# Input tiles, rows of experts 1 to 7, merged tiles and whole numbers turned by transposing DMA transfers instead of TensorE, and three pairs of banks for the experts' outputs

## Chip, cores and metric

One core of a Trainium2 chip runs the whole program in one launch. The metric is the device time in microseconds (us), the median of several runs.

## What is computed

The reference is four layers on 1250 nodes with 1024 features and 20000 edges, each with a layer norm ahead of it and a residual sum behind it:

```python
x = x + _L0_gnn_ref(_layernorm(x), edge_index, L0_gnn_W, L0_gnn_b)
x = x + _L0_ffn_ref(_layernorm(x)[None], L0_ffn_gate_w, L0_ffn_w1, L0_ffn_b1, L0_ffn_w2, L0_ffn_b2)[0]
x = x + _L1_gnn_ref(_layernorm(x), src, dst, L1_gnn_W_self0, L1_gnn_W_neigh0, ..., L1_gnn_b1)
x = x + _L1_ffn_ref(_layernorm(x)[None], L1_ffn_w_gate, L1_ffn_w_up, L1_ffn_w_down)[0]
```

The first is a linear layer and a sum over neighbours with both degrees' inverse roots. The second is a mixture of 8 experts with two of them for each row (`h = gelu(x w1 + b1)`, `y = h w2 + b2`, weighted by the softmax of the gate). The third is two layers of self product plus mean over neighbours times a matrix, with a relu between. The fourth rounds each row to whole numbers of at most 127 and its weights to -1, 0 and 1, and computes `(silu(gate) * up)` and a product down, rounded again ahead of it.

## The kernel before

TensorE contracts over partitions, so every activation that it multiplies by a weight is needed with its features on partitions. The rows come out of the norms with nodes on partitions, so each tile of 128 rows is turned first. Products that need float32's accuracy are made of float16 pairs: a high and a low half of each operand, three matmuls for each product (high by high, high by low, low by high). The 1250 rows are 10 tiles (`NT`); the last has 98 rows.

Every engine has one hand-written program in three parts, one behind the other (`front`, `experts`, `tail`), joined by semaphores. An engine works in the order written, and so does a queue of transfers: SP issues most loads, ACT (ScalarE) some loads and stores, POOL (GpSimd) the indirect ones.

`front`: DVE (VectorE) makes one-hot rows of the edges' ends (`edge`, `edge_more`), and TensorE multiplies them into a matrix of edge counts, tile by tile (`count`, `count_more`), which it flips (`flips`). Beside that, for tile t, ACT norms the rows and writes the high half (`norm`), DVE the low half (`split`), into one buffer `n16`; TensorE turns both (`turn`, line 535, 16 transposes) into two PSUM banks `x_ps`, and ACT copies them to `xT` (`put`, line 422). `linear(t)` (line 587, 48 matmuls in four pieces of 12) follows a tile later. Then come the product with the counts (line 633), the gate and the routing, whose own transposes (`turn_hi`, `turn_lo`) the change leaves alone. SP also fills the table `xs` of the experts' rows with zeros, three transfers of 3.5 MB, early in `front`.

`experts`: the rows lie in `xs` in DRAM, 336 for an expert, each as 1024 high and 1024 low halves (4 KB). ACT loads an expert's rows into `g_row` in units of 128, 128 and 80 rows (`rows_in`, line 1223), an expert and more ahead; TensorE turns a unit (`turn`, line 1317, 16 transposes) just before it multiplies the former expert's unit by its second weights; ACT and DVE copy the two halves out of PSUM (`put`, lines 1208 and 1387). `first` (line 1334) is 96 matmuls of 336 columns in four products, each left by ACT (`hidden`: gelu, then the high half) and DVE (low half). `second` (line 1349) is 24 matmuls for each unit into a pair of banks `y_ps`; there are two pairs, and unit m waits until DVE has left unit m-2 (`leave`, line 1402). Two more banks hold what is turned. Weights stream in by SP through four slots, one split by ACT (line 1203) and DVE (line 1382) for each 512 KB, eight for an expert.

`tail`: POOL fetches results, DVE merges them into X, and the merged tile goes the same way: `norm` on ACT (lines 1689 and 1695), low half on DVE (line 1971), `turn` on TensorE (line 1794), two copies by ACT (`put`, line 1700) to `XT`, then `first` (line 1807, 48 matmuls). TensorE turns tile j+1 in the middle of the products of tile j. ACT leaves the products with `first_hi` (line 1708). Eight feature blocks follow (lines 1834 and 1844), then the second layer (line 1852). The last loop (n = 0 to 11) has for each tile n the self product (line 1882, 48 matmuls) and the neighbours' (line 1901, 40), the gate and up products of tile n-1 (line 1921, 16) and the product down of tile n-2 (line 1930, 8). The whole numbers `whole` (DVE, line 2062) are turned by 8 transposes (line 1891) and copied by ACT (line 1774), those of the hidden layer `gq` (DVE, line 2052) by 4 (line 1909) and copied (line 1781).

## Time and profile before

| | |
|---|---|
| median of 3 runs (lowest to highest) | 1272.5 us (1272.08 to 1273.69) |
| the profiled execution's own time | 1272.79 us |
| its span, first to last instruction | 1271.1 us |
| TensorE busy | 1193.1 us, 94% of the span |
| VectorE, ScalarE, GpSimd busy | 670.8, 427.2, 148.2 us |
| moved by DMA | 159.05 MB, mean 125 GB/s |

The times are of whole executions; the span lies inside one of them and is 1.7 us shorter. Busy times are unions of records and overlap between engines, so they do not add up to the span.

### The profile page before, as it was taken

To read this page: it belongs to the slowest core of one execution; us is meant where nothing else is said; L and a number is where in the kernel's file an instruction comes from. 1 tells how busy PE (TensorE), PEld (TensorE's weight loads), DVE (VectorE), ACT (ScalarE), POOL (GpSimd) and SP (SyncE) were. 2 spreads that over 40 slices of the span, in tenths; PEclk is the share of its full clock that TensorE was granted. 3 is DMA by queue.
4 is the path that set the end of the run, shared out by engine and by line. 5 is a ranking of instruction groups with operands and counts; after the bars stand their busy time and mean duration, and the time that the engine had idled before them with its cause. 6 is when DMAs were issued, how large, how long until landed. Compare 5 with 4: busy or idle time off the path is not lost.

```text
span 1271.1 us, 18190 instructions
## 1 busy us (share of the span) xinstructions
PE 1193.1 (94%) x7204; PEld 636.9 (50%) x7204; DVE 670.8 (53%) x1342; ACT 427.2 (34%) x547; POOL 148.2 (12%) x235
## 2 busy tenths in 40 slices
PE   3899999995999999997999999999999999999993
PEld 2455554553666666673444555555444444444441
DVE  7888885876555555566652432231344343444343
ACT  4355455543544444453453113222212011111110
POOL 3000000243000000004331000000000121112100
PEclk9999999997999999999899999999999999999996
DMA  9600013255987777666542112411122200011001
GB/s 365 273 31 30 22 35 131 82 228 206 319 292 235 241 237 237 208 218 207 197 137 74 52 34 68 132 67 37 63 100 84 100 1 34 34 51 50 34 17 46
DMA packets 53227, 159.05 MB, mean 125 GB/s; under 512 B 6122, under 2 KB 6506, under 8 KB 53136
## 3 DMA queue, kind: packets, MB, share of 16 engines
q1 hardware_dynamic: 35760, 94.17, 21.3%
q0 software_dynamic: 9024, 33.56, 7.6%
q10 hardware_dynamic: 8352, 30.09, 6.9%
q8 instruction: 60, 0.98, 0.3%
q14 instruction: 31, 0.25, 0.1%
HBM read 109.68 MB, written 48.11 MB: 124 GB/s over the span
## 4 chain that ended last, share of the span: by engine, by line
PE 68%; DMA 2%; DVE 2%; ACT 1%; issue 1%; POOL 1%; ACTq 0%; DVEq 0%; SPq 0%; POOLq 0%
PE ps_t L1852 8%; PE ps_e L1349 8%; PE ps_t L1882 8%; PE ps_t L1834 8%; PE ps_t L1807 8%; PE ps_e L1334 8%; PE ps_t L1901 7%; PE ps_t L1844 7%; PE ps_t L1921 3%; PE ps_e L1317 2%; PE ps_t L1930 2%; DMA BIG<-results,slot_i 1%; DMA results<-BIG 1%; PE ps_t L1794 1%; PE ps_t L1891 0%
## 5 line engine op out<-in xcount | busy, mean ns | idle before, releaser
L1349 PE MATMUL ps_e<-BIG 128*128 128x512 f16 (+1 forms) x576 | 128.1, 379 | 0.0
L587 PE MATMUL ps_l<-BIG 128*128 128x512 f16 x480 | 113.6, 387 | 6.2 <-DVE BIG L741 3.9
L1382 DVE SCALAR_TENSOR_TENSOR BIG<-BIG 128x1024 f16<-128x1024 f32 x68 | 82.3, 1224 | 64.1 <-ACT BIG L1203 63.4
L1807 PE MATMUL ps_t<-BIG 128*128 128x512 f16 x480 | 108.1, 386 | 6.9 <-ACT BIG L1700 6.9
L1334 PE MATMUL ps_e<-BIG 128*128 128x336 f16 (+2 forms) x864 | 111.3, 290 | 1.5 <-ACT BIG L1208 1.0
L1882 PE MATMUL ps_t<-BIG,X 128*128 128x512 f16 x480 | 105.2, 379 | 0.0
L1852 PE MATMUL ps_t<-BIG,X 128*128 128x512 f16 x480 | 103.9, 379 | 0.0
L1834 PE MATMUL ps_t<-BIG 128*128 128x512 f16 (+2 forms) x576 | 103.0, 340 | 0.0
L1334 PEld LDWEIGHTS ps_e<-BIG 128*128 128x128 f16 x864 | 79.7, 98 | 33.0 <-ACT BIG L1208 1.2
L633 PE MATMUL ps_l<-BIG 128*128 128x512 f16 x400 | 88.4, 379 | 0.9 <-DVE BIG L914 0.9
L1349 PEld LDWEIGHTS ps_e<-BIG 128*128 128x128 f16 (+1 forms) x576 | 58.9, 104 | 59.1
L1901 PE MATMUL ps_t<-BIG,B 128*128 128x512 f16 x400 | 88.0, 379 | 0.0
L1844 PE MATMUL ps_t<-B,X 128*128 128x512 f16 (+2 forms) x480 | 86.1, 340 | 0.0
L1203 ACT ACTIVATE BIG<-BIG 128x1024 f16<-128x1024 f32 x68 | 70.2, 1047 | 28.3 <-DVE BIG L1402 19.8
L1807 PEld LDWEIGHTS ps_t<-BIG 128*128 128x128 f16 x480 | 47.1, 99 | 63.8 <-issue 8.7
L1834 PEld LDWEIGHTS ps_t<-BIG 128*128 128x128 f16 x576 | 56.2, 98 | 45.7
L1882 PEld LDWEIGHTS ps_t<-BIG,X 128*128 128x128 f16 x480 | 47.0, 98 | 56.6
L1852 PEld LDWEIGHTS ps_t<-BIG,X 128*128 128x128 f16 x480 | 47.0, 98 | 56.3
L587 PEld LDWEIGHTS ps_l<-BIG 128*128 128x128 f16 x480 | 46.0, 100 | 56.0 <-issue 4.2
L1844 PEld LDWEIGHTS ps_t<-B,X 128*128 128x128 f16 x480 | 46.8, 98 | 38.0
L151 POOL TENSOR_SCALAR rstd<-mv 128x1 f32<-128x1 f32 x40 | 16.7, 418 | 395.2 <-DVE mv L146 329.5
L1901 PEld LDWEIGHTS ps_t<-BIG,B 128*128 128x128 f16 x400 | 38.7, 98 | 45.1
(246 smaller groups left out, 1551.0 us busy)
## 6 DMA issues: line engine op xcount, KB each, us to landing
BIG<-w SPq DMA_DIRECT2D x60, 512.0 KB, 4.5
xs<-BIG SPq DMA_DIRECT2D x3, 3584.0 KB, 31.2
X<-x SPq DMA_DIRECT2D x18, 512.0 KB, 8.3
results<-BIG ACTq DMA_DIRECT2D x16, 512.0 KB, 5.1
stage_t<-s SPq DMA_DIRECT2D x32, 256.0 KB, 3.5
g_row<-xs ACTq DMA_DIRECT2D x14, 512.0 KB, 4.7
rows<-BIG SPq DMA_DIRECT2D x10, 512.0 KB, 2.8
xres<-X ACTq DMA_DIRECT2D x10, 512.0 KB, 3.8
```

The costliest lines, as they stand in the source:

```text
L587: mm = pe.matmul(h_ps[:, h, :], xT[:, j % 2, a, k, :], w[:, k, b, h * HALF:(h + 1) * HALF], start=bool(first and (j or i % 3 == 0)), stop= ...
L633: return pe.matmul(sum_ps(2 * n + h), B0[:, m, n * P:(n + 1) * P], N[:, m, a, h * HALF:(h + 1) * HALF], start=(m == 0 and a == 0), stop=(m ...
L1203: act.activation(part, src, ACT.Copy, scale=WS).then_inc(w_hi, 1)
L1334: mm = pe.matmul(h_ps[m % 2][:, some], w1s[:, k, b, f * P:(f + 1) * P], xT[:, e % 2, a, k, some], start=(k == 0 and a + b == 0), stop=(k = ...
L1349: mm = pe.matmul(y_ps(m)[:, h * HALF:(h + 1) * HALF], hT[:, a, k, at:at + n], w2s[:, k, b, h * HALF:(h + 1) * HALF], start=(k == 0 and a + ...
L1382: dve.scalar_tensor_tensor(lo_, src, WS, hi_, ALU.mult, ALU.subtract).then_inc(w_lo, 1)
L1807: mm = pe.matmul(ps[:, 4 + 2 * (j % 2) + h, :], XT[:, k, a, j * P:(j + 1) * P], halves[:, h, k, b, :], start=(k == 0 and a + b == 0), stop ...
L1834: mm = pe.matmul(self_ps[:, c_:c_ + wd_], halves[:, 2 if i < 4 else 0, k, b, at], XT[:, k, a, c_:c_ + wd_], start=(k == 0 and a + b == 0), ...
L1844: mm = pe.matmul(agg_ps[:, c_:c_ + wd_], G0[:, j, a, i * P:(i + 1) * P], B1[:, j, c_:c_ + wd_], start=(j == 0 and a == 0), stop=(j == NT - ...
L1852: mm = pe.matmul(bank1(u), HT[:, j, a, k, :], halves[:, 1 + h, k, b, :], start=(k == 0 and a + b == 0), stop=(k == KD - 1 and a == 1))
L1882: mm = pe.matmul(ps[:, 2 + h, :], HT[:, n, a, k, :], halves[:, h, k, b, :], start=(k == 0 and a + b == 0), stop=(k == KD - 1 and a == 1))
L1901: mm = pe.matmul(ps[:, 4 + h, :], B1[:, m, n * P:(n + 1) * P], G1[:, m, a, h * HALF:(h + 1) * HALF], start=(m == 0 and a == 0), stop=(m == ...
```

## The change

The transposes of TensorE and the copies out of PSUM behind them give way to transposing DMA transfers at four places:

- `front`: all ten input tiles, one transfer of 512 KB each, `n16` to `xT`, issued by SP. The three zero fills move behind the transfers of tiles 2, 3 and 4.
- `experts`: experts 1 to 7, two transfers of 688 KB each (the high and the low halves), straight from `xs` in DRAM to `xT`, issued by ACT. Expert 0 is turned by TensorE as before. The two banks that held turned rows become a third pair for `y_ps`, and unit m waits for unit m-3. Splits of weights move a little.
- `tail`: all ten merged tiles, 512 KB each, `n16` to `XT`, issued by ACT; `XT` has its halves outermost.
- `tail`, last loop: `whole` to `qT` (256 KB) and `gq` to `gT` (128 KB), ten of each, issued by ACT.

```diff
@@ front
+                    for j in range(NT):
+                        sp.wait_ge(lo_ok, j + 1)
+                        if j >= 2:
+                            sp.wait_ge(h_ok, 2 * j - 2)
+                        sp.dma_start_transpose(xT[:, j % 2, :, :, :].rearrange("p h k n -> p (h k) n"), n16.rearrange("p h d -> p (h d)")).then_inc(x_turned[j % 2], 16)
+                        if 2 <= j < 5:
+                            r = j - 2
+                            sp.wait_ge(blank, 1)
+                            sp.dma_start(xs[7 * r * P:7 * (r + 1) * P, :].rearrange("(r p) d -> p r d", p=P),
+                                         m32.unsqueeze(1).to_broadcast([P, 7, D])).then_inc(filled, 16)
+                        sp.wait_ge(n32_ok, j + 1)
+                        if j + 5 < NT:
+                            rows_in(j + 5, j)
+                        else:
+                            rows_in(j - 5, j - 5)
-                            act.wait_ge(turned, j)
+                            act.wait_ge(x_turned[(j - 1) % 2], 16 * ((j - 1) // 2 + 1))
-                                pe.wait_ge(x_out, 2 * j + 2)
+                                pe.wait_ge(x_turned[j % 2], 16 * (j // 2 + 1))
-                            if u == (1 if t else 2):
-                                turn(t)
@@ experts
-                    return flat[0:UNITS[m % 3][1], (4 + 2 * (m % 2)) * HALF:(6 + 2 * (m % 2)) * HALF]
+                    return flat[0:UNITS[m % 3][1], (2 + 2 * (m % 3)) * HALF:(4 + 2 * (m % 3)) * HALF]
+                    def rows_in(e):
+                        at = e * GROUP
+                        for a in range(2):
+                            act.dma_start_transpose(xT[:, e % 2, a, :, :], xs[at:at + GROUP, a * HALF:(a + 1) * HALF].bitcast(F16)).then_inc(x_in[e % 2], 16)
-                        if m >= 2:
-                            pe.wait_ge(y_out, m - 1)
+                        if m >= 3:
+                            pe.wait_ge(y_out, m - 2)
-                                if e + 1 < 8:
-                                    turn(e + 1, i)
                                 second(e, i, q0)
@@ tail
+                    def turn(j):
+                        act.wait_ge(lo_ok, j + 1)
+                        act.dma_start_transpose(XT[:, :, :, j * P:(j + 1) * P].rearrange("p a k n -> p (a k) n"),
+                                                n16[:, j % 2, :, :].rearrange("p a d -> p (a d)")).then_inc(x_turned[j % 2], 16)
                         if j < NT:
                             norm(j)
                         if 2 <= j <= NT:
-                            put(j - 1)
+                            turn(j - 1)
                         if j >= 2:
                             first_hi(j - 2)
-                            act.wait_ge(q_turned, i + 1)
+                            act.wait_ge(whole_ok, i + 1)
                             if i:
                                 act.wait_ge(up_ok, i)
-                            act.activation(qT[:, :, :], ps[:, 0, :].bitcast(F16).rearrange("p (k n) -> p k n", k=KD), ACT.Copy).then_inc(q_out, 1)
+                            act.dma_start_transpose(qT[:, :, :], whole[:, :]).then_inc(q_turned[i % 2], 16)
...
+                            act.dma_start_transpose(gT[:, i % 2, :, :], gq[:, i % 2, :]).then_inc(v_turned[i % 2], 16)
```

On TensorE the three units of expert 0's second product follow each other (line 1317 is the transpose, 1334 the first product, 1349 the second). Before:

```order
L1334 MATMUL ps_e<-BIG 128x336 x96
L1317 MATMUL ps_e<-ident,g_row 128x128 x16
L1349 MATMUL ps_e<-BIG 128x512 x24
L1317 MATMUL ps_e<-ident,g_row 128x128 x16
L1349 MATMUL ps_e<-BIG 128x512 x24
L1317 MATMUL ps_e<-ident,g_row 128x80 x16
L1349 MATMUL ps_e<-BIG 80x512 x24
```

and after the change (lines 1321 and 1336 are the two products there):

```order
L1321 MATMUL ps_e<-BIG 128x336 x96
L1336 MATMUL ps_e<-BIG 128x512 x48
L1336 MATMUL ps_e<-BIG 80x512 x24
L1321 MATMUL ps_e<-BIG 128x336 x96
L1336 MATMUL ps_e<-BIG 128x512 x48
```

Three groups of 16 transposes are gone for each expert but the last.

On ACT the second half of an expert's pass, after the change (1202 and 1204 are the gelu and the high half, 1190 a split, 1210 the transposing transfer, 1219 a store, 1213 the bias):

```order
L1202 ACTIVATE h<-ps_e,b1T 128x336
L1204 ACTIVATE BIG<-h 128x336
L1210 DMA_TRANSPOSE BIG<-xs 128x8x336 x2
L1190 ACTIVATE BIG<-BIG 128x2x512
L1190 ACTIVATE BIG<-BIG 128x1024 x2
L1219 DMA results<-BIG 128x1024
L1190 ACTIVATE BIG<-BIG 128x1024
L1219 DMA results<-BIG 128x1024
L1190 ACTIVATE BIG<-BIG 128x1024
L1202 ACTIVATE h<-ps_e,b1T 128x336
```

Both transfers now stand in one place ahead of five splits and two stores, where three loads and three copies had been spread between the splits.

On ACT in the merged tiles of `tail`, after the change (1675 and 1681 are the norm, 1676 a store of X, 1685 the transposing transfer, 1693 `first_hi`, 1668 a split):

```order
L1675 ACTIVATE BIG<-X,shift,rstd 128x1024
L1676 DMA xres<-X 128x1024
L1681 ACTIVATE BIG<-BIG 128x1024
L1685 DMA_TRANSPOSE BIG<-BIG 128x16x128
L1693 ACTIVATE X<-ps_t 128x1024
L1668 ACTIVATE BIG<-stage_t 128x512
```

The transfer of tile j stands behind the norm of tile j+1, in the place of two copies out of PSUM.

## Rows read from the trace of the kernel before

**Rows 1.** the page, busy time of the engines, share of the span

```profile
PE 1193.1 (94%) x7204; PEld 636.9 (50%) x7204; DVE 670.8 (53%) x1342; ACT 427.2 (34%) x547; POOL 148.2 (12%) x235
```

**Rows 2.** busy time by stretch, one expert (us, engines, clock, DMA share, GB/s)

```profile
356.78:388.37 31.59, 31.59 (x219) 19.26 (x217) 16.74 (x18) 13.89 (x20) 0.00 (x0) 1.00 0.79 261
```

**Rows 3.** the chain that ended last, one expert (start us, us, what)

```profile
356.78 13.68 PE ps_e L1334 x96
370.46 0.89 PE ps_e L1317 x16
371.36 5.18 PE ps_e L1349 x24
...
377.43 5.18 PE ps_e L1349 x24
...
383.19 5.18 PE ps_e L1349 x24
```

**Rows 4.** DMA queues, 325 to 560 us: packets, MB, share of 16 engines

```profile
q1 hardware_dynamic: 13990, 34.27, 45.0%
q10 hardware_dynamic: 6528, 23.47, 30.2%
```

**Rows 5.** DMA issues by line, KB each, median us to landing

```profile
stage_t<-s SPq DMA_DIRECT2D x32, 256.0 KB, 3.5
g_row<-xs ACTq DMA_DIRECT2D x14, 512.0 KB, 4.7
```

**Rows 6.** the order of time in front, one tile (start us, us, engine, line)

```profile
144.90 1.22 DVE L730 TENSOR_TENSOR BIG<-BIG 128x1024 f16<-128x1024 f32 x1
...
156.80 2.75 PE L587 MATMUL ps_l<-BIG 128*128 128x512 f16 x12
```

**Rows 7.** groups of PE instructions, front, 123 to 175.5 us (idle, releaser last)

```profile
L542 PE MATMUL ps_l<-X 128*128 128x384 f16 (+1 forms) x72 | 9.8, 272 | 2.7 <-DVE X L758 2.7
```

**Rows 8.** the order of time, first merged tiles of tail

```profile
599.90 0.33 ACTq L1690 DMA_DIRECT2D xres<-X  x1
...
601.17 1.06 ACT L1695 ACTIVATE BIG<-BIG 128x1024 f16<-128x1024 f32 x1
...
604.20 8.26 PE L1807 MATMUL ps_t<-BIG 128*128 128x512 f16 x24 [4.61 <-ACT BIG L1700]
...
618.56 1.02 ACT L1708 ACTIVATE X<-ps_t 128x1024 f16<-128x1024 f32 x1 [3.69 <-PE ps_t L1807]
...
621.26 1.06 ACT L1695 ACTIVATE BIG<-BIG 128x1024 f16<-128x1024 f32 x1
```

**Rows 9.** the chain that ended last, merged tiles

```profile
612.45 0.89 PE ps_t L1794 x16
613.35 10.36 PE ps_t L1807 x48
```

**Rows 10.** the chain that ended last, last loop

```profile
1114.34 10.36 PE ps_t L1882 x48
...
1125.14 8.63 PE ps_t L1901 x40
1134.00 3.45 PE ps_t L1921 x16
```

**Rows 11.** the order of time, last loop, one pass

```profile
1170.68 0.69 DVE L2062 TENSOR_SCALAR whole<-BIG 128x1024 f16<-128x1024 f32 x1
...
1183.52 3.62 PE L1921 MATMUL ps_t<-BIG,qT 128*128 128x512 f16 x16
```

**Rows 12.** the order of time, end of the kernel

```profile
1245.21 0.69 DVE L2062 TENSOR_SCALAR whole<-BIG 128x1024 f16<-128x1024 f32 x1
...
1248.58 5.23 PE L1921 MATMUL ps_t<-BIG,qT 128*128 128x512 f16 x16
...
1259.43 0.43 DVE L2052 TENSOR_SCALAR stage_t<-stage_t 128x512 f16<-128x512 f32 x1
...
1261.21 3.60 PE L1930 MATMUL ps_t<-BIG,stage_t 128*128 128x512 f16 x8 [0.69 <-ACT stage_t L1781]
```

188 lines of the change are left out of this document (62 added, 126 removed).

## The prediction

> **What bounds the kernel now.** The page's first part comes first: TensorE is busy for 94% of the span, ScalarE for 34% [rows 1]. Then the stretches: in one expert's 31.59 us TensorE has no idle time, VectorE works 16.7 us, ScalarE 13.9, and the DMA engines 79% of it [rows 2]. The chain that ended last shows what a second is spent on: 13.68 us of first products, then three units of 5.18 us, and between them the transposes, 0.89 us for 16 of them, and 0.58 us ahead of the unit of 80 rows (377.43 + 5.18 to 383.19) [rows 3]. So the transposes lie in full on the path there, some 56 ns each. The order of time and the waits show the exceptions: in `front` TensorE itself waits for VectorE's one-hot rows, 2.7 us in three tiles [rows 7], and the starts and the end of `tail` are chains from engine to engine, where a latency counts in full.
>
> **What goes from TensorE, if every transfer lands in time.**
>
> - Experts: 0.89 + 0.89 + 0.58 = 2.36 us [rows 3] in each of seven experts: 16.5 us. Both copies behind them go too (ScalarE and VectorE are not the bound there, so they count as nothing, and stay nothing as long as TensorE has no wait). The third pair of banks is worth nothing by itself, since no unit waits for banks now; it covers a `leave` that comes later than now.
> - Merged tiles: 0.89 us ahead of tiles' second halves [rows 9]; for tiles 2 to 9, 8 × 0.89 = 7.1 us. The transposes of tiles 0 and 1 lie in the starting chain, below.
> - Last loop: between the products of 1114.34 + 10.36 and 1125.14 lie 0.44 us, between 1125.14 + 8.63 and 1134.00 0.23 us [rows 10]. Nine of the first and eight of the second: 4.0 + 1.8 = 5.8 us.
> - `front`: ten times 16 transposes are 8.9 us, but VectorE sets the pace of some tiles. Its 2.7 us of waits [rows 7] fall into three tiles, about 0.9 each, as much as the transposes cost; there the gain turns into a longer wait. I take 4 us of the 8.9, from the tiles where TensorE shows no wait. The ends of this term are 0 and 8.9.
>
> **What the transfers cost.** No row of before shows a transposing transfer. The lower bound is a plain transfer: 512 KB land 4.7 us after issue while the experts' weights stream, 256 KB after 3.5 us [rows 5]. For the upper bound look at pieces: 128 neighbours of a source row go to 128 partitions, so a row is cut into stretches of 128 halves, 256 bytes. A packet of SP's queue has 34.27 MB / 13990 = 2.45 KB and takes 45% of 16 × 235 us / 13990 = 121 ns; one of ACT's queue has 3.6 KB and takes 174 ns [rows 4]. A line through both is 7.5 ns and 46 ns for each KB: 19 ns for 256 bytes. If a piece cost as much as a whole packet of SP, it would be 121 ns. An expert has 336 × 16 = 5376 pieces: 5376 / 16 engines × 19 ns = 6.4 us at the lower price, 40.7 us at the upper. I take the lower, since the two queues' packets lie on a line through nearly nothing, so bytes and not counts cost there; the upper stays in the range.
>
> Where that has to fit:
>
> - Experts. The engines' share of 0.79 × 31.59 = 25.0 us [rows 2] holds 1.38 MB of expert rows in 261 GB/s × 31.59 us = 8.2 MB, 4.2 us by bytes; 20.8 us stay. The shorter pass of 29.2 us leaves 8.4 us. At 6.4 us it fits; up to 25 ns a piece nothing is lost. Latency is no question: the rows are asked for an expert ahead.
> - Merged tiles. On ACT the transfer of tile j-1 stands behind the norm of j, and that behind `first_hi` of j-3. From the end of tile j-3's products to the issue: 621.26 + 1.06 - 618.56 = 3.8 us, and with the wakes and the issue (0.33 us for a plain transfer [rows 8]) some 4.5. The products of tile j-2 take 10.36 us [rows 9]. So landing in under 5.9 us hides; with landing D above that, two tiles take 14.9 + D. D = 4.7 fits by 1.2 us, the thinnest margin of the four places.
> - `front`. VectorE ends the low half at 144.90 + 1.22, the products of that tile begin at 156.80 [rows 6]: 10.7 us of cover, D = 4.7. SP has nothing urgent behind its waits; the zero fills, now after tiles 2 to 4, are needed only by the routing behind this stage. A fill of 3.5 MB may stand ahead of a transposing transfer, but a tile's 17.5 us (52.5 us for three [rows 7]) lie between.
> - Last loop: whole numbers are there at 1171.4, used at 1183.5 [rows 11], 12 us for 3.5.
>
> **Where a latency is on the path,** the transfer costs more than the transposes:
>
> - Start of the merged tiles: the second norm step ends at 602.23, tile 1's products begin at 604.20 [rows 8]. With 0.1 + 4.7 they begin at 607.0: +2.8 us. (Tile 0 is late by as much, but waits there for tile 1 anyway.)
> - End: whole numbers at 1245.90, products at 1248.58; then 1259.86 and 1261.21 [rows 12]. With 3.5 us each (128 KB taken at the 256 KB price) +0.8 and +2.2, less the clock's share, which I leave out: +3.0; I take 2.5.
>
> Sum: -16.5 - 7.1 - 5.8 - 4.0 + 2.8 + 2.5 = -28.1 us. Against the profiled execution's own 1272.79 that is 1244.7; its time stands 0.3 us above the median, so 1244.4 of a median; I say 1244.5. Bounds of this case: `front` 0 or 8.9, D between 3 and 6 us at the exposed places: 1236 to 1252.
>
> **The Trainium skill beside it.** The rows show 56 ns for a transpose in TensorE's stream and nothing of the other way. The Trainium skill, VectorE: DVE Perf Modes, section The three transpose paths, gives 1309 ns for a 128x128 block by DMA, and its section Rules for kernel authors advises TensorE where the output may go to PSUM; no run here shows that figure. If such blocks came one behind another, 16 of them would be an estimated 21 us for 512 KB, and the sum would come out far slower, as in the first rival. The Trainium skill, DMA: Bandwidth & Descriptors, section Latency and other measured facts, gives 261 GB/s for transposing transfers with gaps; by that an expert's 1.38 MB would be an estimated 5.3 us, and the sum stays.
>
> **Rivals.**
>
> 1. *Pieces are dear* (slower). The DMA engines become the experts' bound. It decides at about 37 ns a piece: then a pass takes 20.8 + 12.4 = 33.2 us, 1.6 above 31.59, and seven of these eat the 11.6 us that the other places give. For it: a share of 0.79 is the highest load of any long stretch [rows 2], and nothing shows the price. Against it: the line through the two queues' packets [rows 4]. At 50 ns a pass is 20.8 + 16.8 = 37.6, +6.0 × 7 = +42; merged tiles have D of some 2 + 2048 × 50 ns / 16 = 8.4 us, (14.9 + 8.4) / 2 = 11.65 a tile instead of 11.25, +3, and start 6.5 later; `front` and the last loop with its end give back 5: +46.5, 1319 us. At 121 ns the passes are +30 each, merged tiles and `front` wait as well: beyond 1500. One block after another as above is the same rival by another mechanism.
> 2. *The instruction holds ACT* (slower). A plain transfer takes ACT 0.33 us [rows 8]; one that lists thousands of pieces might hold it for long. Two stand ahead of five splits, and the first split with VectorE's half (as long as such steps elsewhere, 1.06 and 1.22 us [rows 6, 8]) must end before the next expert's first product, 3 × 5.18 = 15.5 us later. So it decides at 13.2 us for the pair. At 20 us for the pair: 6.8 × 7 = +48, merged tiles (7.5 us of holding and a landing behind it) +15, the rest -5: 1331 us. Against it: only the distance to 0.33.
> 3. *Hidden in the experts, eaten elsewhere* (still faster). With a landing D = 8 us merged tiles take (14.9 + 8) / 2 = 11.45, no gain (+1.6) and a start of +6; `front` gives nothing, being VectorE's; the last loop -5.8 and +5. With -16.5: 1263 us.
> 4. *No change:* a mix of rival 3 with a weak form of 1 that ends within 0.2% (2.5 us, about what a measurement of this kernel can tell from no change).
>
> That the transposes don't leave TensorE's path is excluded by the order of its instructions; that they leave and TensorE waits instead is what the rivals say.
>
> **Chances.** Forecast case 0.55; rival 3 0.15; rival 4 0.03; rival 1 0.17; rival 2 0.10. Faster by over 0.2%: 0.70, within: 0.03, slower: 0.27. The range takes the forecast case and rivals 3 and 4 (0.73) and the near part of rivals 1 and 2, up to 1300: low 1236, high 1300. The forecast case alone is 1236 to 1252.
>
> **What would show each step.** TensorE has 776 matmuls fewer. Right: in the chain an expert's pass is 29.2 us with no idle time of TensorE, DMA share 0.85 to 0.95; merged tiles are 10.36 apart, the last loop's passes 24.2 instead of 24.8; TensorE in `front` waits for VectorE more often. Rival 1: first products wait for DMA, landings over 15 us. Rival 2: ACT's queue shows the transposing instruction for microseconds, and first products wait for VectorE's split. Rival 3: merged tiles' products wait for DMA. The forecast is wrong if the time is over 1252, and its mechanism if TensorE idles inside the experts.

## The result, and the profile after

| | before | after |
|---|---|---|
| median of 5 runs, us | 1272.2 (1269.4 to 1273.7) | 1260.4 (1259.8 to 1265.4) |
| ratio, 95% interval | | 0.9917, 0.990 to 0.9934 |
| profiled execution, us; its span | 1272.8; 1271.1 | 1259.8; 1257.9 |
| TensorE busy, matmuls | 1193.1 us, 7204 | 1155.8 us, 6428 |
| ScalarE busy | 427.2 us | 356.6 us |
| DMA packets, of them under 512 bytes | 53227, 6122 | 146210, 101466 |

The change is 11.7 us faster by the medians (10.6 by the ratio), where 28 were forecast. The likeliest case, 1236 to 1252, missed; the direction and the wide range held. All 776 transposes are gone from TensorE, and TensorE's busy time fell by 37.3 us, but the span fell by only 13.2. Read by stages (starts and ends taken from the order of time in both traces), the 13.2 us come out of these pieces:

| stretch | forecast | measured |
|---|---|---|
| front, to expert 0's transposes (319.72 to 318.01) | -4 | -1.7 |
| experts, expert 0's transposes to expert 7's first product | -16.5 | -11.7 |
| from there to tile 1's products | +2.8 | +11.9 |
| merged tiles 1 to 9, to the next product | -7.1 | -7.9 |
| the rest, with the last loop and the end | -5.8 + 2.5 = -3.3 | -3.8 |

Two rows miss by much. The experts first. The chain that ended last in the kernel after (start us, us, what) has six passes like this one; beside the pass of [rows 3] the three groups of transposes are gone and nothing has come in their place:

```profile
357.55 13.68 PE ps_e L1321 x96
371.23 15.54 PE ps_e L1336 x72
386.77 13.68 PE ps_e L1321 x96
```

13.68 + 15.54 = 29.22 us against 31.59 [rows 2], 2.36 each as forecast, and 14.2 us for the six from expert 1 to expert 6. The seventh gain, that of expert 0, is not there: from its transposes to expert 1's first product it is 36.90 us before and 39.38 after, 2.5 longer instead of 2.4 shorter. The order of time of TensorE there (start us, us, line; in brackets the idle time ahead and its releaser):

```profile
318.01 4.66 PE L1301 MATMUL ps_e<-ident,g_row 128*128 128x128 f16 x48 [9.16 <-DMA g_row<-xs]
323.47 11.90 PE L1321 MATMUL ps_e<-BIG 128*128 128x336 f16 x72 [0.80 <-ACT BIG L1195]
338.42 3.59 PE L1321 MATMUL ps_e<-BIG 128*128 128x336 f16 x24 [3.05 <-ACT h L1202]
341.85 15.70 PE L1336 MATMUL ps_e<-BIG 128*128 128x512 f16 x72
```

and of ScalarE and its queue (ACTq):

```profile
330.47 0.48 ACT L1204 ACTIVATE BIG<-h 128x336 f16<-128x336 f32 x1
330.48 2.96 ACTq L1210 DMA_TRANSPOSE BIG<-xs  x1
...
333.48 4.30 ACTq L1210 DMA_TRANSPOSE BIG<-xs  x1
337.82 0.54 ACT L1202 ACTIVATE h<-ps_e,b1T 128x336 f32<-128x336 f32 x1 [4.97 <-issue]
```

The transposing instruction is no issue of 0.33 us like that of a plain transfer [rows 8]: it keeps ScalarE for 2.96 and 4.30 us. The gelu that the fourth product waits for stands behind both, and TensorE waits 3.05 us. The three products ahead take 11.90 us instead of 10.26, since the granted clock is still at the lower level there; it rises at about 326 us here, and at 323 before. That is ahead of the pair, whose first half is issued at 330.48, so these 1.6 us are not its doing; the front alone, without any pair, shows them too (below). With 0.15 us in the transposes ahead the three make 3.05 + 1.64 + 0.15 = 4.8 us, which is the 2.4 forecast and the 2.5 measured:

```profile
318.00:323.00 5.00, 4.66 (x48) 4.48 (x48) 1.67 (x3) 2.34 (x3) 0.00 (x0) 0.50 1.03 351
323.00:326.00 3.00, 2.53 (x10) 1.38 (x11) 1.81 (x3) 2.30 (x3) 0.00 (x0) 0.50 1.03 407
326.00:329.00 3.00, 3.00 (x21) 2.00 (x20) 0.75 (x1) 0.40 (x1) 0.00 (x0) 0.92 0.89 293
```

(busy time by stretch; behind the five engines stand the granted clock, the DMA engines' share and GB/s). The six pairs for experts 2 to 7, issued in experts 0 to 5, hold ScalarE for 5.3 to 7.3 us, about as long. But they stand behind the fourth hidden unit, with 15 us until anything of ScalarE's is needed, and are hidden.

Then the start of the merged tiles. TensorE's order of time, beside [rows 8]:

```profile
564.63 7.25 PE L1787 MATMUL ps_t<-B,ones 128*128 128x512 f16 x30 [2.30 <-DVE BIG L1387]
585.94 12.18 PE L1779 MATMUL ps_t<-BIG 128*128 128x512 f16 x48 [14.06 <-DMA BIG<-BIG]
602.69 64.03 PE L1779 MATMUL ps_t<-BIG 128*128 128x512 f16 x288 [4.57 <-DMA BIG<-BIG]
```

Two waits for DMA, 14.06 and 4.57 us. The chain that ended last shows what lay on the path, a fetch of routed rows first, then the transfer that turns tile 1:

```profile
571.99 13.16 DMA BIG<-results,slot_i
...
592.36 10.28 DMA BIG<-BIG
```

The transfer of tile 0 was issued at 572.00 and landed 13.9 us later, that of tile 1 took 10.3; the forecast had 4.7 for either. The fetch took 13.2 us, where the longest before was 7.7. And while all three were in flight the DMA engines were busy, but moved little (busy time by stretch, columns as above):

```profile
572.00:578.00 6.00, 0.00 (x0) 0.00 (x0) 3.80 (x4) 1.15 (x1) 0.94 (x1) 0.80 1.05 238
578.00:584.00 6.00, 0.00 (x0) 0.00 (x0) 2.09 (x5) 2.81 (x3) 4.32 (x5) 0.50 1.22 95
```

A share of 1.22 at 95 GB/s; one expert before had 0.79 at 261 [rows 2]. A share above 1 says that packets' records overlap, and at so few GB/s that packets stood and waited. The queue's packets show it too. ScalarE's queue (q10) in 401 to 409 us, a pair nearly by itself, and in 578 to 584 us (packets, MB, share of 16 engines):

```profile
q10 hardware_dynamic: 5440, 1.38, 79.4%
```

```profile
q10 hardware_dynamic: 1236, 0.32, 101.4%
```

Nearly all of these are pieces of 256 bytes. 79.4% of 16 × 8 us / 5440 is 18.7 ns for one, the price that the prediction took (19 ns); 101.4% of 16 × 6 us / 1236 is 79 ns, waiting included.

With that the path of tile 1 reads: its second half comes from VectorE at 587.94 + 1.17 = 589.11, behind the late fetch, 8.2 us after its norm at 580.95 where it was 3.6 before (594.88 to 597.24 + 1.23), 4.6 more. From there to the products it was 5.7 us before, 2.5 of them a wait of the copies for the norm of tile 2, and is 13.6 now: 3.3 until the same norm lets the transfer be issued, then 10.3 until it lands, 7.9 more. Tile 1's own norm stands 0.5 us earlier after expert 7's first product. That is 4.57 + 7.85 - 0.51 = 11.9 us, as measured. The norm of tile 2 and the transfer of tile 1 on ScalarE:

```profile
591.08 1.24 ACT L1675 ACTIVATE BIG<-X,shift,rstd 128x1024 f32<-128x1024 f32 x1 [7.29 <-POOL shift L155]
592.36 2.13 ACTq L1685 DMA_TRANSPOSE BIG<-BIG  x1
```

How long each kind of transposing transfer holds its queue and when it lands, as the view of one line gives it (min, median, max in ns, then us to landing):

```profile
L302 SPq DMA_TRANSPOSE BIG<-BIG x10: 1322/1889/2012, 23.1 to 178.6; - x10
...
DMA to landing us min/median/max: 4.3/4.3/4.4
...
L1685 ACTq DMA_TRANSPOSE BIG<-BIG x10: 1334/3454/5259, 572.0 to 677.6; - x10
...
DMA to landing us min/median/max: 4.3/7.4/13.9
...
L1766 ACTq DMA_TRANSPOSE stage_t<-stage_t x10: 1206/1242/1299, 1038.0 to 1245.6; - x10
...
DMA to landing us min/median/max: 2.4/2.5/3.8
```

Line 302 (front) and line 1685 (merged tiles) move the same 512 KB from `n16`. In front they land after 4.3 us, ten times alike; in the merged tiles after 4.3 to 13.9. Line 1766 is the hidden layer's 128 KB; the 256 KB of the whole numbers (line 1759) hold the queue for 1.2 us and land after 3.3. Front also shows why its gain is small: the waits of TensorE for VectorE's one-hot rows grew from 17.3 us in 9 to 22.8 us in 14.

```profile
PE ps_l L531 <- DVE X L745: 22.8, 14, 10.6
PE ps_t L1779 <- DMA BIG<-BIG: 18.9, 3, 14.1
```

### The profile page after: what moved, and what is told of

It reads as the page before. It is cut to its first block, busy times and chain, and to the rows that moved or that the text cites. A ratio compares the mean times of both kernels' runs of the same rounds, so it can differ in the third digit from the quotient of the medians.

```text
span 1257.9 us, 16510 instructions
## 1 busy us (share of the span) xinstructions
PE 1155.8 (92%) x6428; PEld 595.7 (47%) x6428; DVE 657.3 (52%) x1321; ACT 356.6 (28%) x466; POOL 147.3 (12%) x235
## 2 busy tenths in 40 slices
DMA packets 146210, 173.33 MB, mean 138 GB/s; under 512 B 101466, under 2 KB 101850, under 8 KB 146128
## 4 chain that ended last, share of the span: by engine, by line
PE 67%; DMA 4%; DVE 2%; issue 1%; ACT 1%; ACTq 0%; POOL 0%; DVEq 0%; SPq 0%
PE ps_e L1336 9%; PE ps_e L1321 8%; PE ps_t L1818 8%; PE ps_t L1848 8%; PE ps_t L1800 8%; PE ps_t L1859 7%; PE ps_t L1779 7%; PE ps_t L1810 7%; PE ps_t L1872 3%; PE ps_t L1881 2%; DMA BIG<-BIG 1%; DMA BIG<-results,slot_i 1%; ACTq L1210 0%; PE ps_e L1301 0%; DVE X L1893 0%
## 5 line engine op out<-in xcount | busy, mean ns | idle before, releaser
L1779 PE MATMUL ps_t<-BIG 128*128 128x512 f16 x480 | 107.5, 387 | 18.9 <-DMA BIG<-BIG 18.9
L1747 ACT ACTIVATE stage_t<-ps_t,ffn_k_gate 128x512 f32<-128x512 f32 x10 | 6.9, 687 | 203.3 <-PE ps_t L1872 203.3
```

The lines of the kernel that those rows point to most:

```text
L1779: mm = pe.matmul(ps[:, 4 + 2 * (j % 2) + h, :], XT[:, a, k, j * P:(j + 1) * P], halves[:, h, k, b, :], start=(k == 0 and a + b == 0), stop ...
```

## The experiments

Each is the changed kernel with one edit, unless it says otherwise. Times are medians; ratios are to the kernel before on the same chip, with the 95% interval. Beside them stands the changed kernel's 0.9917. In the expectations theory Q is "the instruction holds the queue of the engine that issues it", theory C the collision at the start of the merged tiles, F and W two causes for it.

### The start of the merged tiles

**Merged tiles on TensorE again** (`merged_te`), transposes, copies and their order as in the kernel before:

```diff
-                            turn(j - 1)
+                            put(j - 1)
...
@@ TensorE
-                        first(j, range(2)).then_inc(g0_ok, 1)
+                        first(j, range(1))
+                        if 0 < j < NT - 1:
+                            turn(j + 1)
+                        first(j, range(1, 2)).then_inc(g0_ok, 1)
...
```

> Edit: the ten merged tiles are turned on TensorE again, as in the kernel before; front, experts and last loop as in the changed kernel. From the stages' stretches (start of the merged tiles +11.9 us, tiles 1 to 9 -7.9 us): 4 us faster than the changed kernel, 1256.5. Theory C (start is lost to the transposing transfers of tiles 0 and 1 and what they do to the fetches): the start takes 57.9 us again between expert 7's first product and tile 1's products, 1256 to 1257.5. Rival S (the start is late because the experts stage ends differently, whoever turns the tiles): the start stays at 65 us or more, and the time is 1266 or above.

1253.4 us, 0.9864 (0.9847 to 0.988), 7 us faster than the changed kernel. Tile 1's products begin at 591.06, 58.1 us after expert 7's first product (58.1 in the kernel before, 70.0 in the changed one), and the longest fetch takes 7.7 us again. Theory C holds for the start, rival S falls. Tiles 1 to 9 take 100.4 us there and 95.4 with transfers. So the transfers are worth 5.0 us once they run: the 7.1 of the transposes, less 1.9 us that tile 1's products lose to the lower clock in the changed kernel and a wait of 0.3.

**Only tiles 0 and 1 on TensorE** (`two_te`):

```diff
                         if j < NT:
                             norm(j)
-                        if 2 <= j <= NT:
+                        if j == 2:
+                            put(1)
+                        if 3 <= j <= NT:
                             turn(j - 1)
...
```

> Edit: merged tiles 0 and 1 alone are turned on TensorE, tiles 2 to 9 by transfers. Theory C: start as in the kernel before (57.9 us instead of 69.8), tiles 1 to 9 as in the changed kernel: 9 to 12 us faster than the changed kernel, 1248.5 to 1251.5, faster than both kernels. Rival M (the collision moves: the transposing transfer of tile 2 now meets the fetches of tiles 3 and 4 and lands after over 10 us, where tile 2's products wait): 3 to 7 us faster only, with a wait of TensorE for DMA ahead of tile 2 or 3 of over 3 us.

1259.5 us, 0.9901 (0.9888 to 0.9914): about 1 us gained. Rival M came, larger than expected. Tile 1's products start at 591.50, and then the first transfer, tile 2's, lands 18.2 us after its issue. TensorE's order of time in this run, and one stretch of six microseconds from that wait:

```profile
591.50 11.85 PE L1805 MATMUL ps_t<-BIG 128*128 128x512 f16 x48 [4.60 <-ACT BIG L1690]
614.08 85.11 PE L1805 MATMUL ps_t<-BIG 128*128 128x512 f16 x384 [10.73 <-DMA BIG<-BIG]
```

```profile
602.00:608.00 6.00, 1.35 (x7) 0.39 (x4) 3.02 (x3) 2.67 (x3) 1.63 (x2) 0.99 1.31 77
```

77 GB/s at a share of 1.31. A piece of 256 bytes costs 90.2% of 16 × 6 us / 870 packets = 100 ns there. In these two runs the collision belongs to no tile; it comes with the first transposing transfer that meets fetches, stores and weight loads.

**The store apart** (`store_apart`): ScalarE issues the store of a tile's rows to `xres` once the transfer ahead has landed.

```diff
+                        if j < NT:
+                            if j:
+                                act.wait_ge(x_turned[(j - 1) % 2], 16 * ((j + 1) // 2))
+                            act.dma_start(xres[j * P:(j + 1) * P, :], X[:, j, :]).then_inc(x_st[j % 4], 16)
```

> Edit: in the merged tiles' stage the store of tile j's rows (512 KB to DRAM) is issued at the end of step j, once tile j-1's transposing transfer has landed, instead of ahead of it. Theory W: no store is in flight with a transposing transfer, so landings fall from a median of 7.4 us (13.9 for tile 0) to about 5, tile 1's products start 3 to 8 us earlier, and the time falls to 1253 to 1257. Rival F (the indirect fetches are what collides): landings of 10 us and more stay at tiles 0 to 2, the time stays within 2 us of 1260.4 or rises, since ScalarE now waits for landings.

1262.5 us, 0.9931 (0.9914 to 0.9948). The landings keep their median (7.5 us), and tile 0's products wait 15.67 us, although the stores of rows stand at 570.18 and 590.41, and its transfer, issued at 574.89, lies between them. As a cause of the late landings the store falls; rival F stands.

**The fetches held** (`fetch_held`):

```diff
                         if j < NT - 2:
+                            pool.wait_ge(x_turned[max(j - 1, 0) % 2], 16 * (max(j - 1, 0) // 2 + 1))
                             fetch(2 * j + 4)
```

> Edit: in the merged tiles' stage GpSimd issues the fetches for tile j+2 only when the transposing transfer of tile j-1 (tile 0 for j = 0) has landed. Theory F (indirect fetches collide with the transposing transfers): landings of the transposing transfers fall to 5 us, tile 0's to 8 or less, and fetches to 6; the time falls by 2 to 6 us. Theory W (the stores collide): landings stay at 7 us and over, and the start gets later by the held fetches; 1260 to 1268.

1265.8 us, 0.9945 (0.9928 to 0.9962): slower than the changed kernel, and yet theory F is right about the landings. Tile 0's transfer lands after 6.6 us instead of 13.9, tile 1's after 4.5 instead of 10.3, the longest fetch takes 7.2 instead of 13.2, and tile 1's products start at 597.79 instead of 602.69, 63.0 us after expert 7's first product instead of 70.0:

```profile
578.38 12.51 PE L1780 MATMUL ps_t<-BIG 128*128 128x512 f16 x48 [6.69 <-DMA BIG<-BIG]
597.79 23.39 PE L1780 MATMUL ps_t<-BIG 128*128 128x512 f16 x96 [6.91 <-DMA BIG<-BIG]
```

The time is lost after that: GpSimd waits 52.2 us for landings in all, the fetches come late, five later tiles wait 0.3 to 3.1 us for their transfer, and tiles 1 to 9 take 106.1 us instead of 95.4. The expected sign was wrong since I had counted the landings and not the held fetches as a cost of their own.

### Expert 0, and when a pair may be issued

**Later rows** (`rows_later`):

```diff
                                 split(7, q0)
-                                rows_in(1)
...
                             if e < 6:
-                                rows_in(e + 2)
+                                rows_in(e + 2 if e else 1)
...
                             for i in range(3):
+                                if e == 0 and i == 2:
+                                    rows_in(2)
```

> Edit: the two transposing transfers for expert 1 are issued behind the fourth hidden unit of expert 0 instead of behind the first, those for expert 2 behind expert 0's second group of splits. Theory Q (the instruction holds ScalarE's queue): in the changed kernel the pair for expert 1 holds ScalarE for 2.96 + 4.30 us between the hidden units 0 and 1, product 3 waits 3.05 us for a hidden unit, and TensorE runs at the lower clock for some 1.6 us more; behind the edit no product of expert 0 waits for ScalarE, the stretch from expert 0's first product to its second products falls from 18.4 us to about 13.7, and the whole by 3.0 to 4.7 us, to 1255.7 to 1257.4. Rival W (the DMA engines are full there with weight transfers, and what expert 0 loses is lost to them whoever issues when): the stretch stays over 16.5 us or the time comes back as a wait at expert 1's first product; the whole within 1 us of 1260.4.

1270.4 us, 0.9984 (0.997 to 0.9997), 10 us slower than the changed kernel. For expert 0 theory Q holds: its first products take 13.7 us and no product waits for ScalarE (the granted clock was up before they began in this execution, so 1.6 of the 4.7 us may be none of the edit's doing). What was lost came at a place that neither theory named. The pair for expert 2, now issued 0.4 us behind a store and at the same time as two loads of weights, holds ScalarE for 16.5 us, and expert 1's third product waits 10.9:

```profile
350.49 0.35 ACTq L1219 DMA_DIRECT2D results<-BIG  x1
350.84 2.36 SPq L1118 DMA_DIRECT2D BIG<-w  x2
350.86 16.50 ACTq L1210 DMA_TRANSPOSE BIG<-xs  x2
```

**The store near** (`store_near`): is it the store?

```diff
                             hidden(4 * e + 3)
+                            if e:
+                                store(3 * e - 1)
                             if e < 6:
                                 rows_in(e + 2)
```

> Edit: in experts 1 to 6 the store of the preceding expert's last unit (320 KB to DRAM) is issued right ahead of the two transposing transfers of rows, instead of some 14 us ahead of them. Theory W (a transposing transfer that is in flight together with a store to DRAM from the same queue collapses: in the run with the later rows the pair issued 0.37 us behind a store held ScalarE for 16.5 us, and the DMA engines showed a share of 1.2 to 1.3 at only 129 to 165 GB/s): the pairs in experts 2 to 7 hold ScalarE for over 8 us instead of 5.3 to 7.3, with a landing of over 8 us instead of 5.1, and the time rises by 5 us or more. Rival K (that hold had another cause: four such transfers within 14 us, or weight loads that started with it): holds stay at 5.3 to 7.3 us, the time within 1.5 us of the changed kernel's 1260.4.

1260.4 us, 0.9911 (0.9896 to 0.9926), no change. The five pairs behind a store hold ScalarE a little longer (6.7 to 7.8 us instead of 5.4 to 7.3) and land later (5.9 instead of 5.1), which stays hidden. Neither the 8 us of theory W nor the full rival K: a store of 320 KB costs a pair up to two microseconds, not eleven.

**SyncE issues the pair** (`sp_rows1`), behind four loads of 512 KB on its own queue:

```diff
-                    weights(4, range(4, 72))
+                    weights(4, range(4, 8))
+                    turned_in()
+                    weights(4, range(8, 72))
@@ ScalarE
+                                if e == 0:
+                                    act.wait_ge(x_in[1], 32)
                                 rows_in(e + 2)
```

ScalarE's own pair waits until that of SyncE has landed. The Trainium skill, DMA: Bandwidth & Descriptors, section Silent corruption: two transposing streams in flight at once, asks for that; no run here shows what happens without it.

> Edit: the two transposing transfers for expert 1 are issued by SyncE, behind the four weight loads of expert 0's second half, instead of by ScalarE behind its first hidden unit; SyncE has nothing to issue there until a stage buffer comes free some 5 us later. Theory Q (what expert 0 loses is that the instruction holds ScalarE between two hidden units; the run with the later rows gave 13.7 us for expert 0's first products instead of 18.4): the stretch from the first product of expert 0 to that of expert 1 is 29 to 30 us instead of 33.9, with no pair issued next to a store; 1255 to 1257. Rival W2 (DMA engines have no room there: weights for expert 0's second products or expert 1 come late behind the held SyncE): the stretch stays over 32 us, time within 1.5 us of 1260.4 or above.

1266.7 us, 0.9958 (0.9945 to 0.9972), 6 us slower than the changed kernel. Both had a part in it again. Expert 0's products no longer wait for ScalarE, but SyncE is held for 21.02 us, ScalarE waits for that pair until 345.81 with its own pair and the splits behind it, the loads for expert 1 come late, and its first product waits 6.63 us for a split. The longest hold of all runs is here (order of time; busy time by stretch):

```profile
316.95 2.67 SPq L1120 DMA_DIRECT2D BIG<-w  x4
319.67 21.02 SPq L1129 DMA_TRANSPOSE BIG<-xs  x2
340.73 2.12 SPq L1118 DMA_DIRECT2D BIG<-w  x4
```

```profile
330.00:334.00 4.00, 4.00 (x31) 2.75 (x29) 1.81 (x3) 3.96 (x6) 0.00 (x0) 1.00 1.24 69
```

**Why are the pairs for experts 2 to 7 spared?** The order of time of the changed kernel gives a hint. While a pair holds ScalarE no split runs, so no buffer comes free, and SyncE issues no load until the pair is through. The pair has the DMA engines nearly to itself:

```profile
401.07 5.62 ACTq L1210 DMA_TRANSPOSE BIG<-xs  x2
...
409.07 0.33 SPq L1120 DMA_DIRECT2D BIG<-w  x1
```

That company is what makes the difference is tested by two runs that add the same work at two moments (that the held ScalarE is what keeps company away is read from the order of time, and no run changes it): five copies of 512 KB from DRAM to DRAM, which nothing reads, on GpSimd's queue, beside the pair (`copy_beside`) or some 10 us behind it (`copy_apart`).

```diff
+                    for e in range(1, 6):
+                        pool.wait_ge(h_hi, 4 * e + 4)
+                        pool.dma_start(spill[(e - 1) * P:e * P, :], xs[e * P:(e + 1) * P, :]).then_inc(spilled, 16)
```

and for the other run

```diff
-                        pool.wait_ge(h_hi, 4 * e + 4)
+                        pool.wait_ge(y_ok, 3 * e + 2)
```

> Edit: the changed kernel with five added copies of 512 KB from DRAM to DRAM by GpSimd's queue, whose result nothing reads, one in each of experts 1 to 5, released by the same hidden unit as the pair of transposing transfers. Theory X (a transposing transfer that shares the DMA engines with other transfers collapses to 50 to 150 GB/s; in the passes of the changed kernel it is spared, because the held ScalarE frees no weight buffers and SyncE issues no loads meanwhile): the pairs in those passes hold ScalarE for 9 us and more instead of 5.4 to 7.3, the engines show shares over 1.1 at under 170 GB/s for longer, and first products or second products wait for splits: over 5 us slower than the changed kernel. Rival B (only bytes count): 512 KB more are about 2 us of the engines' time in a pass with over 3 us of slack: within 1.5 us of 1260.4, as in the run with the copies apart.

> Edit: the same five copies, each released by the second unit of the same expert, some 10 us after the pair, when it has landed. Theory X: the copies meet only plain transfers; pairs hold ScalarE for 5.4 to 7.3 us as in the changed kernel and the time stays within 1.5 us of 1260.4. Rival B: the same as with the copies beside the pair, whichever that is.

Beside: 1289.1 us, 1.0122 (1.0091 to 1.0152). Apart: 1261.5 us, 0.9934 (0.9914 to 0.9953). The same bytes cost 28 us more when they are in flight with the pairs (the profiled execution beside is the slowest of its four, 1295.1 us). The five pairs beside a copy hold ScalarE for 11.2 to 17.2 us. The first of them, and the engines during its second half:

```profile
373.73 17.16 ACTq L1216 DMA_TRANSPOSE BIG<-xs  x2
```

```profile
383.00:390.00 7.00, 5.65 (x27) 2.81 (x24) 0.00 (x0) 0.00 (x0) 0.00 (x0) 1.00 1.33 103
```

With the copy apart the pairs hold ScalarE for 5.3 to 6.4 us. Bytes explain nothing here: 1.38 MB of rows and 0.5 MB of copy need 7 us at the 261 GB/s of [rows 2], and took over 17. Of the two, theory X stands: company costs.

**Rows one expert ahead** (`rows_next`):

```diff
-                                rows_in(1)
...
-                            if e < 6:
-                                rows_in(e + 2)
+                            rows_in(e + 1)
```

> Edit: every pair of transposing transfers is issued behind the fourth hidden unit of the expert just ahead of the one that it is for (expert e+1's during e, 15.5 us before its first product), so that expert 0 has one pair, behind its hidden units, and none between them. Theory Q with X: no product of expert 0 waits for ScalarE (4.7 us less than the changed kernel); holds of 5.3 to 7.5 us and landings of 5 to 8 us fit into 15.5 us; 1255 to 1257. Rival L: the rows land too late for the next expert, first products show waits for DMA in the passes: 1260 or above.

1262.5 us (1256.5 to 1267.4), 0.9939 (0.9921 to 0.9956), no gain. No product waits for its rows, so rival L has no part in it, and expert 0's first products are done in 15.3 us (13.7 and the clock's 1.6) instead of 18.4. A product of expert 1 waits 0.87 us for ScalarE. And there is now a pair in expert 6 as well, where the changed kernel had none. It holds ScalarE for 6.67 us just where its splits have the least room, since expert 7's hidden units are short:

```profile
515.73 6.67 ACTq L1210 DMA_TRANSPOSE BIG<-xs  x2
```

```profile
530.49 4.18 PE L1319 MATMUL ps_e<-BIG 128*128 128x128 f16 x72
536.51 1.51 PE L1319 MATMUL ps_e<-BIG 128*128 128x128 f16 x24 [1.84 <-ACT h L1202]
```

From expert 7's first product to the start of `tail` it is 34.0 us instead of 31.9. The hold was moved, and in this execution, the fastest of its six, 2 of the 3 us were given back. What the slower ones lose no trace shows.

### The parts by themselves

**The front undone** (`front_te`) **and the front alone** (`front_only`, from the kernel before):

```diff
@@ front_te: SyncE
-                    for j in range(NT):
-                        sp.wait_ge(lo_ok, j + 1)
-                        sp.dma_start_transpose(xT[:, j % 2, :, :, :].rearrange("p h k n -> p (h k) n"), n16.rearrange("p h d -> p (h d)")).then_inc(x_turned[j % 2], 16)
@@ front_te: TensorE
+                            if u == (1 if t else 2):
+                                turn(t)
```

The second has the same lines with the signs turned, in the kernel before. Both excerpts leave out lines.

> Edit: the front stage alone as in the kernel before (transposes of the input tiles on TensorE, copies on ScalarE, zero fills ahead); everything else as in the changed kernel. Theory V (VectorE's one-hot rows pace the front; the transposes taken out of TensorE's stream come back as its waits for VectorE, 22.8 us in 14 instead of 17.3 in 9): slower than the changed kernel by only 1 to 2.5 us, 1261.5 to 1263. Rival L (the front is worth its transposes, but the transfers' landings eat it): the trace of the changed kernel then has waits of TensorE for DMA in front; this run differs from the changed kernel by over 4 us.

> Edit: the kernel before with the front's part of the change alone (input tiles turned by transfers from SyncE, zero fills moved). Theory V (VectorE paces the front): 1 to 2.5 us faster than the kernel before, as the stage showed (-1.7), ratio 0.998 to 0.9992. Rival P (the front's part is worth the 9 us that undoing it in the changed kernel cost): 8 us or more faster, ratio under 0.994.

The front alone: 1271.0 us, 0.9987 (0.9975 to 0.9998), 1.7 us by the ratio with an interval of 0.3 to 3.2, within what theory V had. Its trace has the stage 1.7 us shorter, but expert 1's first product begins at 356.62, as in the kernel before: expert 0's first products take 15.24 us instead of 13.85 at the lower clock, with no pair near them. The front undone: 1269.8 us (1264.6 to 1272.7), 0.9975 (0.9961 to 0.9989), 9 us slower than the changed kernel, where 1 to 2.5 were expected. That is the number of rival L, but not its sign: TensorE never waits for DMA in the changed kernel's front. In the profiled execution, the fastest of the eleven and only 4.8 us slower than the changed kernel's, the front itself gives 2.4 us, and experts 0 and 1 another 3.8, because expert 0's pair now holds ScalarE for 3.74 + 6.50 us instead of 2.96 + 4.30 and the fourth product waits 6.03 us; later stages give 1.4 back. What the slower executions lose besides no trace shows.

**The experts alone** (`experts_only`, the kernel before with the experts' part):

```diff
+                        for a in range(2):
+                            act.dma_start_transpose(xT[:, e % 2, a, :, :], xs[at:at + GROUP, a * HALF:(a + 1) * HALF].bitcast(F16)).then_inc(x_in[e % 2], 16)
```

> Edit: the kernel before with the experts' part alone (rows of experts 1 to 7 by transposing transfers, three pairs of banks). By the stages of the changed kernel: six passes give 2.36 us each, expert 0 loses 2.5, so -11.7 and 1260 to 1262, ratio 0.990 to 0.992. If expert 0's loss depends on when the pair meets the weight loads (the front is 1.7 us later here), the loss may be up to 6 us more: 1266.

1264.0 us, 0.9936 (0.9922 to 0.9951), 8 us faster; nearer the second case of the expectation. The passes from expert 2 on are 29.22 us; the pair for expert 1 holds ScalarE for 3.65 + 6.66 us and a product waits 6.11, then one of expert 1 waits 1.64. By the ratios front and experts together are worth more than the two apart: the kernel with merged tiles on TensorE has both and the last loop, 17 us, where the parts add to 1.7 + 8 + the last loop's 2 to 4.5. The rest lies at expert 0, in how the pair meets the traffic of that moment. It is no fixed property of the program's text: the run `store_apart` has the changed kernel's front and experts, word for word, and its pair held ScalarE for 3.90 + 6.06 us. The twelve traces with this pair fall into two groups. SyncE issues four loads of 512 KB, and then comes the pair, here in `experts_only`:

```profile
328.19 7.58 SPq L1131 DMA_DIRECT2D BIG<-w  x4
```

```profile
331.57 3.65 ACTq L1223 DMA_TRANSPOSE BIG<-xs  x1
335.25 6.66 ACTq L1223 DMA_TRANSPOSE BIG<-xs  x1
```

In four traces (`experts_only`, `front_te`, `store_apart`, `copy_beside`) the clock is up before expert 0's products, and the pair is issued 3.4 us after the first of these loads: its second half holds ScalarE for 5.2 to 6.7 us, and the fourth product waits 4.9 to 6.1. In the other eight, the changed kernel's among them, the clock rises later, the first hidden unit with it, and the pair comes 4.8 to 5.3 us after the loads: 4.2 to 5.0 us and 2.7 to 3.6. So a pair closer behind loads holds longer. No run sets this distance by itself, and why the clock rises when it does stays open.

**The last loop undone** (`loop_te`):

```diff
-                            act.dma_start_transpose(qT[:, :, :], whole[:, :]).then_inc(q_turned[i % 2], 16)
+                            act.activation(qT[:, :, :], ps[:, 0, :].bitcast(F16).rearrange("p (k n) -> p k n", k=KD), ACT.Copy).then_inc(q_out, 1)
```

> Edit: the changed kernel with whole numbers turned on TensorE again, as in the kernel before. By the stages: the passes of the last loop go from 24.17 back to 24.84 us (about +6 over nine), the end gives back the two exposed landings (-2 to -3): 3 to 4.5 us slower than the changed kernel, 1263.5 to 1265. If the landings at the end cost as much as the passes gain: within 1 us of 1260.4.

1262.5 us, 0.9931 (0.9915 to 0.9948), 2 us slower than the changed kernel by the medians, with intervals as wide as that; from the loop's first product to the end of the span it is 274.1 instead of 269.5 us, 4.5. The end's wait for whole numbers is 10.7 us with the transfer and 7.4 + 1.2 with transposes and copy.

**Two pairs of banks** (`two_pairs`):

```diff
-                    return flat[0:UNITS[m % 3][1], (2 + 2 * (m % 3)) * HALF:(4 + 2 * (m % 3)) * HALF]
+                    return flat[0:UNITS[m % 3][1], (4 + 2 * (m % 2)) * HALF:(6 + 2 * (m % 2)) * HALF]
-                        if m >= 3:
-                            pe.wait_ge(y_out, m - 2)
+                        if m >= 2:
+                            pe.wait_ge(y_out, m - 1)
```

> Edit: the changed kernel with two pairs of banks for the experts' outputs, as before. Forecast (the third pair is worth nothing while no unit waits for banks): within 1.5 us of 1260.4. Rival G (VectorE's leaves now come late, behind splits that wait for the held ScalarE, so that third units wait for banks): a wait of TensorE for VectorE's leave in each pass, over 2 us slower than the changed kernel.

1260.5 us, 0.9913 (0.9893 to 0.9933): within the forecast's band. The waits of rival G are there, four of them, 1.16, 0.61, 0.17 and 0.32 us, and `tail` starts 3.2 us later; the collision at its start was milder in that execution (10.39 us of waiting instead of 14.06) and took it back. So the third pair hides some 2 us of late leaves, and no more.

### The best of both

**Rows one expert ahead, merged tiles on TensorE** (`best`):

```diff
-                                rows_in(e + 2)
+                            rows_in(e + 1)
...
-                            turn(j - 1)
+                            put(j - 1)
...
```

> Edit: rows issued one expert ahead as in the run above, and merged tiles turned on TensorE. If both effects add: -4.7 and -7.1 against the changed kernel's 1260.4 give 1247.5 to 1250, faster than both kernels. If the collapse only moves to another place (a pair held for over 10 us somewhere), 1253 or above.

1253.6 us, 0.9858 (0.9843 to 0.9872). The second case: its pair in expert 6 gives the same wait as above (1.76 us), and it is no better than `merged_te` alone. Either is 7 us faster than the changed kernel and, by the ratios, 17 to 18 faster than the one before.

## Why the prediction was right or wrong

The span fell by 13.2 us instead of 28.1. The 14.9 between them are 9.1 at the start of the merged tiles, 4.8 at expert 0 and 2.3 in front, less 0.8 and 0.5 that the merged tiles and the rest gave beyond their terms.

- **Experts, -16.5: right in six of seven.** Each pass is 29.22 us with no idle time of TensorE, the DMA share there 0.75 to 0.95. The bytes fitted, and the lower price was right: a piece costs 18.7 ns where 19 were taken. Prices like those of rival 1 came only in company, in the changed kernel with 79 ns at the start of the merged tiles and not in the experts' passes. What failed is the sentence that ScalarE and VectorE "count as nothing". It costed the two instructions at an issue, although rival 2 said what to ask; and it did not look at where the first pair stands, between hidden units 0 and 1 of expert 0, where the slack is one product of 3.4 us, not 15.5. Rival 2 came true at this one place, with 3.05 us of waiting. The 1.6 us at the lower clock came besides, and no term of the sum stood for them.
- **The latency, "512 KB land 4.7 us after issue": right in front, wrong at the exposed places.** 4.3 us ten times in front; 13.9, 10.3 and a median of 7.4 in the merged tiles. The step that failed is D = 4.7 at the merged tiles' start. It took a landing from a plain transfer among plain transfers, and treated the DMA engines as a sum of bytes and pieces. In these traces they are that only while a transposing transfer is nearly alone. The pair of copy runs shows it (28 us for the same bytes), and the held fetches show it at the very place.
- **Start of the merged tiles, +2.8: mis-sized by 9.1.** The term ran from the norm of tile 2 to the landing. Of the miss, 4.6 is that this norm itself comes late, behind the fetch that the transfer of tile 0 slowed down: it begins 58.4 us after expert 7's first product (591.08) instead of 53.8 (599.90 [rows 8]). The prediction had only asked how long the transfer takes, and not what it does to the other transfers of its path. 5.6 is the landing, 10.3 us instead of 4.7. 1.1 is given back, since the transfer is issued with the norm's second step (592.36) and not behind it. The sentence in brackets, that tile 0 is late by as much and waits for tile 1 anyway, had the path right and the size wrong: tile 0's products are 12.2 us late, and TensorE still waits 4.57 us for tile 1 behind them.
- **Merged tiles, -7.1: right**, -7.9, with one wait of 0.3 us. Another 1 us is the clock's and was in no term: tile 1's products lose 2.9 us at the lower level before and 1.9 after. The transfers hide, though the landings are longer than the 5.9 us that were named as the limit, because the issue comes earlier than costed: tile 3's stands at 617.65, 2.7 us after the end of tile 1's products (614.9) and not 4.5, so that a landing of 7.7 us fits.
- **Front, -4: the reason was right, the size was not.** The waits of TensorE for VectorE grew by 5.5 us, so most of the transposes' 8.9 came back as waiting. The 4 were a choice between 0 and 8.9, and 1.7 lies between them; the front alone gives 1.7 with an interval of 0.3 to 3.2.
- **Last loop and end, -5.8 + 2.5: right.** -3.8 in the stage, of which -5.8 lie ahead of the last wait for whole numbers and +2.0 behind.
- **The third pair of banks, nothing: nearly right**, it hides 2 us of late leaves.
- **The rivals.** Rival 3 gave 1263 us, near the result, and its sign came: merged tiles' products wait for DMA, 18.9 us in three waits. Its mechanism, gained in the experts and lost to landings elsewhere, is nearer to the runs than the forecast case. That its number fits so well is luck in part: it has +6 for the start (11.9 measured), no gain in the steady tiles (7.9) and in the loop with its end -0.8 (-3.8), and all seven of the experts. The chance of the forecast case, 0.55, was too high for a case in which four places must each be undisturbed.
- **The Trainium skill's rules beside it.** The 1309 ns for a block of 128x128, one after another, are not what the trace shows: 16 such blocks land after 4.3 us in front. The Trainium skill, VectorE: DVE Perf Modes, section Rules for kernel authors, advises TensorE where the output may go to PSUM; by the runs that is right for the merged tiles here (7 us) and wrong for the experts (8 us the other way: TensorE has no idle time, and its transposes lie in full on the path). The Trainium skill, Advanced Engine Details and Errata, section X-Bar Transpose (TRN2), says that such transfers are as fast as regular ones. Front bears that out (4.3 us; a plain 512 KB takes 4.7 [rows 5], while weights stream); the merged tiles and the copy runs do not, and there the measurement decides.

## What to carry to other kernels

A transposing transfer is a trade: it takes transposes out of a full TensorE stream, and in these runs it wanted the DMA engines and its queue's engine to itself. Put it where the issuing engine has several microseconds of slack behind it, and where nothing else is in flight (the experts here: 2.4 us gained a pass); at the head of a chain, or next to fetches and loads, TensorE's transposes were the better choice here. When such a transfer is costed, count what it does to its neighbours, not only when it lands itself; a DMA share above 1 at a third of the usual GB/s is the sign to look for.

## What the runs showed of the hardware

- A transposing instruction holds its engine's queue: 1.2 us for 128 KB and for 256 KB, 1.3 to 2.0 us for 512 KB in front and 1.3 to 5.3 in the merged tiles, 2.5 to 4.3 us for 688 KB in the changed kernel, and up to 17.2 us (ScalarE) and 21.0 us (SyncE) for a pair in company. A plain one takes 0.33 us.
- A piece of 256 bytes takes 18.7 ns of a DMA engine in a pair nearly by itself, and 79 and 100 ns in two stretches of company, waiting included.
- The same transfer of 512 KB lands after 4.3 us alone and after up to 18.2 us among fetches, stores and loads; in such stretches the engines show a share of 1.2 to 1.3 at 69 to 109 GB/s, and the other transfers slow down as well (a fetch of 5.8 us takes 13.2 to 17.5).
- How long such a stretch is differs from one execution to the next: kernels with transposing transfers in bad company spread over 8 to 14 us (1281.5 to 1295.1 with the copies beside), the kernel before over 6.4 at most.
- Why packets wait in that company was not settled. Of the arrival orders that were run, a pair behind four loads of weights on the same queue is the worst (21.0 us), and one behind a store of 320 KB hardly suffers.
